# A reordered setup and three late pieces of work moved from VectorE to GpSimd in an attention and expert block

## Chip, cores and metric

One core of a Trainium2 chip runs the kernel. The metric is the device time of one execution in microseconds; lower is better.

## The reference

```python
mod = (_silu(c) @ wmod).reshape(16, 6, 1, -1)          # six modulation vectors per batch
sa, ca, ga, sb, cb, gb = (mod[:, i] for i in range(6)) # ga, gb are kept at least 0.25 away from zero
h = _layernorm(x) * (1 + ca) + sa                      # x: 16 batches x 512 rows x 128
x = x + ga * attention(h)                              # 16 heads of 8, biases, softmax over 512 keys
h = _layernorm(x) * (1 + cb) + sb                      # the second norm
scores = h @ gate_w.T                                  # 8 experts, the best 2 of each row, softmax over the 2
y = sum over the 2 experts of gating * (silu(h @ wg.T) * (h @ wu.T)) @ wd.T    # inner width 176
return x + gb * y
```

## The kernel before

**Stages.** The setup (the first 38 us) loads all of `x` into one area of SBUF, loads and turns the weights, works out the mean and the reciprocal root of every row of all 16 batches (`prm`), and prepares batch 0. Then follow 17 passes of `batch(b)`, for b = -1 to 15, each of 16 slots of 2 half slots; I call a half slot a step (0 to 31). Step for step TensorE makes a pair of score tiles (L827), VectorE takes the maximum of each row of both (L1293), and 16 steps later TensorE makes the shifted scores again (L836), ScalarE exponentiates them (L1061) and TensorE weighs the values (L854). The looks at batch 0 are steps 16 to 31 of `batch(-1)`, in which there are no exponentials yet. Last comes the expert stage: the rows, sorted by expert in DRAM (`xs_d`), are taken in 144 tiles of 128 rows, 18 tiles to a `pair`.

**Order.** Each engine runs its own program in program order, and semaphores join them. TensorE's small jobs share one PSUM bank and are put at fixed steps by `misc_at`: in a pass b, v(b+1) at step 8, hT(b+2), the turned normalised rows, at step 22, q(b+2) at step 24, shift(b+1) at step 25, k(b+2) at step 28. So in `batch(-1)` hT(1) stands at step 22, and TensorE can't pass it before GpSimd's `first_norm(1)` has written `x_n`. `first_norm(1)` needs two loads by SyncE, `x_a` and `prm_a`; the second comes from `prm_d` in DRAM, so `prm` must first have been stored there.

**The stacks.** The scores want q and k in three bfloat16 parts each. GpSimd's `split` makes the parts with four instructions per matrix (L1539 to L1545), and SyncE's `load_stack` copies each part into its places with six DMAs per matrix (L528), after the whole split.

**The setup's order.** On SyncE: constants and `x`, the three expert weights (`ffn_nat`, L472 to L476), the rows of ones (L484), then a wait for `prm` of the first four batches, its store (L489) and a wait for its landing, and only then the stacks of batch 0 (`batch(-1)`). On VectorE, `moments([0])` handles the 16 row tiles of batches 0 to 3, with Newton steps for the root; `moments([1, 2, 3])` the other 48. On TensorE and ScalarE, `ffn_weights()` turns and drains the expert weights before `batch(-1)`.

**The last batch.** After pass 15 the remaining misc jobs are run between the first 32 expert tiles by the list `LATE`: (NB, 10), which is x1(15), at tile 6; (NB, 12) at tile 8; (NB+1, 2), "where" of batch 14, at tile 12; (NB+1, 3), h2T(15), the turned second norm, at tile 17; (NB+2, 2), "where" of batch 15, at tile 31. Batch 15's second norm is done by VectorE in nine portions at tiles 9 to 17 (`last_norm`), and the row places of batches 14 and 15 by VectorE in four portions each at tiles 13 to 16 and 32 to 35 (`late_place`), with the end of it on GpSimd (`take_rows`). All other batches have both on GpSimd (`second_norm`, `place_rows`). GpSimd also issues one indirect DMA for each expert tile's result (L1703), which waits on `y_taken`, and the late scatters of h2 (L1638). SyncE loads a tile 8 tiles ahead into one of 18 slots, once the result that used the slot has landed (`y_stored`). The map of the second half of the tiles is made by VectorE from tile 32 on.

Of the kernel before, what the change touches and what calls it, by code (L numbers as in the profile page):

```python
# [99 lines left out]
NORM_AT, PLACE_AT = LATE.index((NB, 12)) + 1, (LATE.index((NB + 1, 2)) + 1, LATE.index((NB + 2, 2)) + 1)  # L100
POOL_O, POOL_ROWS, POOL_PLACE = 0, 0, (LATE.index((NB + 1, 2)) + 1, LATE.index((NB + 2, 2)) + 3)
COUNT_AT = (NB - 1, 0)
MAP_BURST = 3
NORM_STEPS, ROUTE_STEPS, PLACE_STEPS = 5, 17, 10
# [64 lines left out]
def adaln_block(nc, x, Wq, bq, Wk, bk, Wv, bv, Wo, bo, gate_w, wg, wu, wd, c, wmod,  # L169
                ident_c, tri_c, rank_c, slots_c, map_c, place_c, out):  # L170
    with ExitStack() as ctx:
# [85 lines left out]
        ln2 = sb("ln2", [P, 3, QT])  # L257
# [84 lines left out]
        prm_ready = sem("prm_ready")  # L342
        prm_stored = sem("prm_stored")
# [66 lines left out]
        N_SETUP = SETUP_FFN + len(FFN_GROUPS)  # L410

# [33 lines left out]
        def _(sp):  # L445
# [19 lines left out]
            for q in range(1, 4):  # L465
# [6 lines left out]
            sp.dma_start(ffn_nat[:, 0, :].rearrange("p (k d) -> p k d", d=D),  # L472
                         wg.rearrange("e i d -> (e i) d").rearrange("(k p) d -> p k d", p=P)).then_inc(ffn_loaded, 16)
            sp.dma_start(ffn_nat[:, 1, :].rearrange("p (k d) -> p k d", d=D),
                         wu.rearrange("e i d -> (e i) d").rearrange("(k p) d -> p k d", p=P)).then_inc(ffn_loaded, 16)
            sp.dma_start(ffn_nat[:, 2, :].rearrange("p (e i) -> p e i", e=NE),  # L476
                         wd.rearrange("e d i -> d e i")).then_inc(ffn_loaded, 16)

# [37 lines left out]
            def load_stack(i, n, d):  # L516

                b = batch_of(n, d)
                st, parts = ((q_st, q_parts), (k_st, k_parts))[i]
                if i == 0:  # L520

                    if d is None and n <= 1:
                        sp.wait_ge(ones_stacked, 64)
                    if d is None and n == NB - 1:
                        sp.wait_ge(st_ready, STEPS * (NB - 2))
                wait(sp, split_ready, lambda n: 2 * n + i + 1, n, d)
                for u, part in enumerate(PART_OF[i]):
                    sp.dma_start(st[n % 2][u:P:SIDE // DK, :, :], parts[:, part, :]).then_inc(stacked[i], 16)  # L528
# [30 lines left out]
            def batch(b, d=None):  # L559
# [8 lines left out]
                if b == -1:  # L568
                    load_x_a(1, d)
# [17 lines left out]
            sp.wait_ge(prm_ready, 3)  # L587
# [121 lines left out]
        def _(pe):  # L709
# [23 lines left out]
            def ffn_weights():  # L733
                bank = setup_bank(SETUP_MOD2)
                pe.matmul(bank[0:NB, 0:3 * D], c_t[:, :], wmod_s[:, 3 * D:6 * D], start=True, stop=True).then_inc(setup_filled, 1)
                pe.wait_ge(ffn_loaded, 48)
                for i, (w, c0, n, width) in enumerate(FFN_GROUPS):
                    bank = setup_bank(SETUP_FFN + i)
                    for m in range(n):
                        mm = pe.transpose(bank[0:width, P * m:P * (m + 1)],  # L740
                                          ffn_nat[:, w, width * (c0 + m):width * (c0 + m + 1)], ident[:, :])
                    mm.then_inc(setup_filled, 1)
# [70 lines left out]
            def slot(b, k, d=None):  # L813
# [4 lines left out]
                    for half in range(2):  # L818
# [53 lines left out]
            ffn_weights()  # L872
            pe.wait_ge(setup_drained, N_SETUP)
            pe.wait_ge(fills_done, 7)
            pe.wait_ge(more_loaded, 16 * N_MORE)
            for b in range(-1, FIRST):
# [14 lines left out]
            def turn_rows(m, q, d):  # L891

                along(pe, x_loaded[m % SLOTS], lambda q: 16 * ((PAIR * q + m) // SLOTS + 1), q, d)
                along(pe, xt_taken, lambda q: PAIR * q + m, q, d)
# [18 lines left out]
            def down(m, q, d, e):  # L913
                along(pe, hidt_taken, lambda q: PAIR * q + m + 1, q, d)
# [58 lines left out]
        def _(act):  # L973
# [17 lines left out]
            act.wait_ge(setup_filled, SETUP_MOD + 1)  # L991
            act.copy(mod[:, :, :].rearrange("p a b -> p (a b)"), ps[:, SETUP_MOD % 2, 0:3 * NB]).then_inc(setup_drained, 1)

            def ffn_weights():
                act.wait_ge(setup_filled, SETUP_MOD2 + 1)
                act.copy(mod_r[:, :, :].rearrange("p a d -> p (a d)"), ps[0:NB, SETUP_MOD2 % 2, 0:3 * D]).then_inc(setup_drained, 1)
                for i, (w, c0, n, width) in enumerate(FFN_GROUPS):
                    act.wait_ge(setup_filled, SETUP_FFN + i + 1)
                    act.copy((wd_t if w == 2 else wgu_t[:, w, :, :])[:, c0:c0 + n, :].rearrange("p k d -> p (k d)"),
                             ps[0:width, (SETUP_FFN + i) % 2, 0:P * n]).then_inc(setup_drained, 1)  # L1000

            def prm_of(n):

                return prm_a if n else prm[:, 0, :]

            def normalise_first():
# [5 lines left out]
                ins.then_inc(xn_ready, 1)  # L1012

# [32 lines left out]
            def slot(b, k, d=None):  # L1046
                    g, hh = divmod(k, GROUP)
                    s = NG * b + g
                    for half in range(2):
# [7 lines left out]
                        if 0 <= s < NS:  # L1057
                            pair_at = 2 * (hh // 2)
                            wait(act, st_ready, lambda b: STEPS * b + step + 1, b, d)
                            for side in range(2):  # L1060
                                act.activation(probs[:, g % 2, pair_at + side, S * t:S * (t + 1)],  # L1061
                                               ps[:, bank_of(EXP_BANK, side, step), :], ACT.Exp, scale=SCALE).then_inc(exps_done, 1)
                        other = misc_at(b, k, half)
# [14 lines left out]
            normalise_first()  # L1078
# [3 lines left out]
            ffn_weights()  # L1082
# [11 lines left out]
            def pair(q, d=None):  # L1094
                for m in range(PAIR):
                    i = PAIR * q + m
                    if i + 1 < NTILE:
                        along(act, xt_ready, lambda q: PAIR * q + m + 2, q, d)
                        along(act, gu_ready, lambda q: PAIR * q + m, q, d)
                        act.copy(x_t[(m + 1) % 2], ps[:, XT_BANK, 0:P]).then_inc(xt_taken, 1)  # L1100
                    if i < NTILE:
                        along(act, gu_ready, lambda q: PAIR * q + m + 1, q, d)
                        along(act, hid_ready, lambda q: PAIR * q + m - 1, q, d)
# [22 lines left out]
        def _(dve):  # L1126
# [17 lines left out]
            def moments(quarters):  # L1144

                for q in quarters:
# [602 lines left out]
```

## Time and profile before

| | us |
|---|---|
| median of the 3 runs | 1209.3 |
| lowest and highest run | 1204.02 and 1210.21 |
| the profiled execution, its own time | 1199.67 |
| the profiled execution's span | 1197.8 |
| busy: TensorE / VectorE / ScalarE / GpSimd | 1007.2 / 902.4 / 804.9 / 657.5 |
| mean granted clock of TensorE over the span | 0.966 |

The span runs from the first to the last instruction; the own time is 1.87 us longer. The busy shares are means over stages with different limits. A row of the chain or the timeline tells its start, its length and what it is; a bracket tells the idle time before it and what ended it. PE is TensorE, DVE VectorE, ACT ScalarE, POOL GpSimd, and SPq SyncE's queue.

### The profile page before, as it was taken

What the parts mean: (1) busy time and instruction counts of PE and PEld (TensorE: products, weight loads), DVE (VectorE), ACT (ScalarE), POOL (GpSimd) and SP (SyncE); (2) the same over time, 40 slices, a digit from 0 to 9 for tenths busy, and PEclk for the clock granted to TensorE, in tenths of its full rate; (3) what the DMA queues carried; (4) which work ended last, traced back from release to release, by engine and by line L of the source; (5) the groups of instructions that cost most, each with busy time, mean ns of one, the idle gap of its engine ahead of it and who ended that gap; (6) DMA issues with size and microseconds to landing.
All of it is one profiled execution on the core that took longest, in us unless ns stands there. A gap on an engine that the chain in (4) does not pass through costs nothing.

```text
span 1197.8 us, 24640 instructions
## 1 busy us (share of the span) xinstructions
PE 1007.2 (84%) x6482; PEld 413.3 (35%) x6483; DVE 902.4 (75%) x2130; ACT 804.9 (67%) x1808; POOL 657.5 (55%) x909
## 2 busy tenths in 40 slices
PE   4679999998898888888889898896887777888894
PEld 2222322322222222222223222231245555666672
DVE  7788989898898989989898898989625353355554
ACT  3278888887887878777787887886854333444440
POOL 6324164673857557484755748563465556555551
PEclk9669999999999999999999999999998899999998
DMA  7222121132212122121212212120132233244566
GB/s 247 62 63 56 32 72 51 54 97 58 79 36 81 49 65 67 39 85 36 72 49 67 74 32 83 42 58 24 42 75 76 70 78 81 81 144 143 153 210 233
DMA packets 98605, 96.33 MB, mean 80 GB/s; under 512 B 21861, under 2 KB 77778, under 8 KB 98514
## 3 DMA queue, kind: packets, MB, share of 16 engines
q1 hardware_dynamic: 89810, 77.34, 23.2%
q0 software_dynamic: 8704, 17.97, 4.5%
q8 instruction: 33, 0.54, 0.2%
q14 instruction: 58, 0.48, 0.1%
HBM read 40.91 MB, written 28.60 MB: 58 GB/s over the span
## 4 chain that ended last, share of the span: by engine, by line
PE 46%; issue 13%; DVE 13%; POOL 10%; ACT 7%; another core or an unknown queue 5%; SPq 3%; DMA 2%; DVEq 0%; POOLq 0%; ACTq 0%
PE ps L854 10%; DVE maxes L1293 8%; PE ps L827 8%; PE ps L901 6%; PE ps L836 5%; PE ps L917 5%; ACT probs L1061 5%; PE ps L909 4%; PE ps L769 2%; POOL rest L1543 2%; PE ps L761 1%; DMA q_st<-shift_l 1%; PE ps L786 1%; PE ps L765 1%
## 5 line engine op out<-in xcount | busy, mean ns | idle before, releaser
L1293 DVE TENSOR_REDUCE maxes<-ps 128x1 f32<-128x512 f32 x1024 | 649.7, 682 | 92.4 <-PE ps L827 64.7
L1061 ACT ACTIVATE probs<-ps 128x512 f32<-128x512 f32 x1024 | 558.3, 601 | 125.2 <-PE ps L836 100.7
L854 PE MATMUL ps<-probs,v_aug 128*32 128x512 f32 x2048 | 274.8, 609 | 0.8 <-ACT o_aug L1056 0.8
L827 PE MATMUL ps<-k_st,q_st 62*128 62x512 bf16 x1024 | 205.2, 397 | 75.6 <-DVE maxes L1293 70.2
L836 PE MATMUL ps<-q_st,k_st 64*128 64x512 bf16 x1024 | 198.6, 384 | 22.1 <-ACT probs L1061 11.6
L827 PEld LDWEIGHTS ps<-k_st,q_st 62*128 62x128 bf16 x1024 | 49.3, 93 | 335.4 <-DVE maxes L1293 316.0
L1471 DVE COPY probs<-ps 88x256 f32<-88x256 f32 x144 | 60.4, 420 | 135.2 <-PE ps L909 72.4
L1580 POOL TENSOR_TENSOR shift_h<-shift_n,one 16x128 bf16<-16x128 f32 x64 | 24.9, 389 | 247.6 <-ACT shift_n L1039 246.2
L901 PE MATMUL ps<-wgu_t,probs 128*128 x288 | 122.6, 509 | 31.2 <-ACT probs L1100 16.7
L1638 POOL DMA_INDIRECT xs_d<-h,rows_o x128 | 125.2, 978 | 35.9 <-issue 35.9
L1703 POOL DMA_INDIRECT ys_d<-probs,k_st x72 | 70.2, 975 | 57.7 <-ACT probs L1110 39.3
L1703 POOL DMA_INDIRECT ys_d<-probs,q_st x72 | 69.6, 967 | 55.4 <-ACT probs L1110 41.5
L917 PE MATMUL ps<-wd_t,probs 88*128 x576 | 94.4, 288 | 0.1
L1100 ACT COPY probs<-ps 128x128 f32<-128x128 f32 x143 | 37.7, 264 | 72.5 <-PE ps L895 45.3
L917 PEld LDWEIGHTS ps<-wd_t,probs 88*128 88x128 f32 x576 | 79.6, 200 | 2.8 <-issue 0.4
L854 PEld LDWEIGHTS ps<-probs,v_aug 128*32 128x32 f32 x2048 | 40.4, 108 | 91.9 <-issue 84.4
L909 PE MATMUL ps<-ident,probs 128*88 128x128 f32 x288 | 58.7, 287 | 15.9 <-DVE probs L1475 12.0
L836 PEld LDWEIGHTS ps<-q_st,k_st 64*128 64x128 bf16 x1024 | 51.2, 94 | 49.4 <-ACT probs L1061 20.5
L1589 POOL TENSOR_TENSOR o_n<-o_s,o_rs 128x128 f32<-128x128 f32 x64 | 26.2, 410 | 70.7 <-DVE o_rs L1190 67.4
L901 PEld LDWEIGHTS ps<-wgu_t,probs 128*128 128x128 f32 x288 | 45.4, 198 | 39.2 <-issue 38.8
L1475 DVE TENSOR_TENSOR probs<-probs,ps 128x176 f32<-128x176 f32 x144 | 46.9, 326 | 14.2 <-ACT probs L1104 13.0
L1110 ACT ACTIVATE probs<-ps,k_st 128x128 f32<-128x128 f32 x72 | 26.5, 368 | 43.6 <-PE ps L917 31.2
(244 smaller groups left out, 1259.7 us busy)
## 6 DMA issues: line engine op xcount, KB each, us to landing
q_st<-q_parts SPq DMA_DIRECT2D x96, 128.0 KB, 2.4
k_st<-k_parts SPq DMA_DIRECT2D x96, 128.0 KB
probs<-ys_d SPq DMA_DIRECT2D x24, 256.0 KB, 3.9
q_st<-xs_d SPq DMA_DIRECT2D x72, 65.0 KB
k_st<-xs_d SPq DMA_DIRECT2D x72, 65.0 KB
probs<-L_attn_x SPq DMA_DIRECT2D x4, 1024.0 KB, 8.5
x_r<-L_attn_x SPq DMA_DIRECT2D x16, 256.0 KB
x_d<-x_s SPq DMA_DIRECT2D x16, 256.0 KB
```

The lines of the kernel that those rows point to most:

```text
L827: mm = pe.matmul(ps[:, bank_of(SCORE_BANK, side, step), :], q_st[bs % 2][rows, js, P * t:P * (t + 1)], k_st[bs % 2][rows, js, :], start=Tr ...
L836: mm = pe.matmul(ps[:, bank_of(EXP_BANK, side, step), :], k_st[b % 2][rows, j, P * t:P * (t + 1)], q_st[b % 2][rows, j, :], start=True, st ...
L854: mm = pe.matmul(ps[VW * i:VW * (i + 1), PV_BANK, :], v_aug[bp % 2][:, hh, GROUP * gp + i, :], probs[:, gp % 2, i, S * hh:S * (hh + 1)], s ...
L901: pe.matmul(ps[:, GU_BANK + m % 2, 0:2 * INTER].rearrange("p (a h) -> p a h", a=2), x_t[m % 2], wgu_t[:, :, :, :].rearrange("p a c h -> p ...
L909: mm = pe.transpose(ps[0:HALF, HT_BANK, P * i:P * (i + 1)], hid[m % 2][:, HALF * i:HALF * (i + 1)], ident[:, :])
L917: mm = pe.matmul(ps[:, Y_BANK + m % 2, 0:D], hid_t[m % 2][:, P * i:P * (i + 1)], wd_t[:, bass.ds(e * 2 + i, 1), :].rearrange("p a d -> p ( ...
L1061: act.activation(probs[:, g % 2, pair_at + side, S * t:S * (t + 1)], ps[:, bank_of(EXP_BANK, side, step), :], ACT.Exp, scale=SCALE).then_i ...
L1293: dve.tensor_reduce(maxes[g % 2][:, side, hh // 2, tile:tile + 1], ps[:, bank_of(SCORE_BANK, side, step), :], AX.X, ALU.max).then_inc(maxe ...
L1471: dve.tensor_copy(hid_t[(m - 1) % 2], ps[0:HALF, HT_BANK, 0:2 * P]).then_inc(hidt_taken, 1)
L1475: dve.tensor_tensor(hid[m % 2], silu[m % 2], ps[:, GU_BANK + m % 2, INTER:2 * INTER], ALU.mult).then_inc(hid_ready, 1)
L1638: pool.indirect_dma_start(xs_d, bass.IndirectOffsetOnAxis(ap=rows_o[:, v:v + 1], axis=0), h2[n % 2][:, v // QT, v % QT, :], None).then_inc ...
L1703: pool.indirect_dma_start(ys_d, bass.IndirectOffsetOnAxis(ap=x_in[m % SLOTS][:, D + 1:XW].bitcast(U32), axis=0), y_out[m % SLOTS], None).t ...
```

## The change

1. **Stacks by parts.** For batch 0, `load_stack` sends each part as soon as it exists, two parts of each matrix before the split is complete. The DMAs are the same twelve.
2. **Order of the setup.** SyncE no longer issues the expert weights (ScalarE does, after batch 0's k), and stores `prm` after batch 0's stacks. Turning and draining the expert weights becomes one group per step, at steps 20 to 29 of `batch(-1)`, in the banks of the exponentials.
3. **First moments.** VectorE works out batch 0 alone first (4 tiles, `first_moments`), then only the statistics of the others (`x_stats`). The 60 reciprocal roots of the other batches go to GpSimd in one instruction with `pow`, after batch 0's splits (`roots_of_all`). The store of `prm`, and behind it the load of `x_a` and `prm_a`, waits for them.
4. **Late work.** `last_norm`, `late_place` and `take_rows` go; GpSimd runs `second_norm(15)` at tile 7 and `place_rows` of batches 14 and 15 at tiles 13 and 34.
5. **Waits.** Of the expert stage's waits, six that another wait implies are dropped (two each on ScalarE and VectorE, two on TensorE, of which one stays for the last tile).

```diff
+POOL_O, POOL_ROWS, POOL_NORM, POOL_PLACE = 0, 0, LATE.index((NB, 12)) - 1, (LATE.index((NB + 1, 2)) + 1, LATE.index((NB + 2, 2)) + 3)
...
+        FFN_AT = 2 * NG * GROUP - AHEAD_STEPS + 4
...
         @block.sync
...
-            sp.dma_start(ffn_nat[:, 0, :].rearrange("p (k d) -> p k d", d=D),
-                         wg.rearrange("e i d -> (e i) d").rearrange("(k p) d -> p k d", p=P)).then_inc(ffn_loaded, 16)
...
+                if d is None and n == 0:
+                    for made, part in enumerate((2, 1) if i else (0, 1)):
+                        sp.wait_ge(pool_step, 3 * i + made + 1)
+                        for u in range(STACK_DMAS):
+                            if PART_OF[i][u] == part:
+                                sp.dma_start(st[0][u:P:SIDE // DK, :, :], parts[:, part, :]).then_inc(stacked[i], 16)
                 wait(sp, split_ready, lambda n: 2 * n + i + 1, n, d)
                 for u, part in enumerate(PART_OF[i]):
-                    sp.dma_start(st[n % 2][u:P:SIDE // DK, :, :], parts[:, part, :]).then_inc(stacked[i], 16)
+                    if d is not None or n or part == (0 if i else 2):
+                        sp.dma_start(st[n % 2][u:P:SIDE // DK, :, :], parts[:, part, :]).then_inc(stacked[i], 16)
...
                 if b == -1:
+                    sp.wait_ge(prm_ready, 3)
+                    sp.wait_ge(root_step, ROOT_STEPS)
+                    store_prm(slice(0, EARLY))
+                    sp.wait_ge(prm_stored, 16)
                     load_x_a(1, d)
...
-            sp.wait_ge(prm_ready, 2)
-            store_prm(slice(0, EARLY))
-            sp.wait_ge(prm_stored, 16)
             batch(-1)
...
         @block.tensor
...
+                        if b == -1 and 0 <= step - FFN_AT < len(FFN_GROUPS):
+                            turn_ffn_weights(step - FFN_AT)
                         misc_steps(b, k, half, d)
...
         @block.vector
...
-            settled(moments([0]))
+            first_moments().then_inc(prm_ready, 1)
+            x_stats(range(1, 3)).then_inc(x_stats_done, 1)
...
             dve.tensor_scalar(prm[:, :, CA], mod[:, 1, :], 1.0, None, ALU.add).then_inc(prm_ready, 1)
+            x_stats(range(3, NB)).then_inc(x_stats_done, 1)
...
-            settled(moments([1, 2, 3]))
...
-                        along(dve, y_ready, lambda q: PAIR * q + m - 2, q, d)
-                        along(dve, hidt_ready, lambda q: PAIR * q + m - 1, q, d)
-                    if 0 <= i - NORM_AT < 9:
-                        last_norm(i - NORM_AT)
-                    for n, first in zip((NB - 2, NB - 1), PLACE_AT):
-                        if 0 <= i - first < 4:
-                            late_place(n, i - first)
...
         @block.gpsimd
...
+            def roots_of_all():
+
+                spread_out = lambda v: v.rearrange("p (b t) -> p b t", t=QT)
+                late = slice(QT, NT)
+                rstd, nmr = prm[:, 1:NB, RSTD:RSTD + QT], prm[:, 1:NB, NMR:NMR + QT]
+                pool.wait_ge(x_stats_done, 2)
+                pool.tensor_tensor(rs4[:, 0, late], mv[:, late, 1], eps[:, :].to_broadcast([P, NT - QT]), ALU.add).then_inc(root_step, 1)
+                pool.wait_ge(root_step, 1)
+                pool.tensor_tensor(rs4[:, 1, late], rs4[:, 0, late], minus_half[:, :].to_broadcast([P, NT - QT]), ALU.pow).then_inc(root_step, 1)
+                pool.wait_ge(root_step, 2)
+                pool.tensor_tensor(rstd, spread_out(rs4[:, 1, late]), one[:, :].unsqueeze(2).to_broadcast([P, NB - 1, QT]), ALU.mult)
+                pool.tensor_tensor(rs4[:, 2, late], mv[:, late, 0], rs4[:, 1, late], ALU.mult).then_inc(root_step, 1)
+                pool.wait_ge(root_step, 3)
+                pool.tensor_tensor(nmr, blank[:, 0:1].unsqueeze(2).to_broadcast([P, NB - 1, QT]), spread_out(rs4[:, 2, late]), ALU.subtract
+                                   ).then_inc(root_step, 1)
+
             split("q", 0, None)
             split("k", 0, None)
+            roots_of_all()
...
+                    if i == POOL_NORM:
+                        second_norm(NB - 1, None)
                     for n, first in zip((NB - 2, NB - 1), POOL_PLACE):
                         if i == first:
-                            take_rows(n)
+                            place_rows(n, None)
```

## Rows read from the trace of the kernel before

**Rows 1.** Windows: us; busy PE, PEld, DVE, ACT, POOL; clock; DMA share; GB/s.

```profile
0.00:37.80 37.80, 17.94 (x70) 10.50 (x71) 26.52 (x172) 13.58 (x30) 20.40 (x30) 1.00 0.78 236
...
62.20:78.00 15.80, 13.13 (x53) 4.03 (x57) 13.05 (x21) 10.98 (x21) 2.01 (x4) 0.50 0.31 90
...
884.00:1000.00 116.00, 87.95 (x470) 64.52 (x468) 50.55 (x190) 47.75 (x153) 66.19 (x74) 0.90 0.28 74
```

**Rows 2.** The chain that ended last, its part in the setup: start, us, what.

```profile
12.60 5.98 SPq L474
...
24.37 3.79 DMA prm_d<-prm
...
34.65 0.61 SPq L528
35.30 2.40 DMA k_st<-k_parts
...
38.34 3.16 DVE maxes L1293 x5
```

**Rows 3.** Timeline of the setup.

```profile
7.33 3.19 DVE L1149 BATCH_NORM_STATS2 probs<-probs 128x6 f32<-128x128 f32 x16 [6.48 <-DMA probs<-L_attn_x]
...
10.56 1.17 DVE L1152 BATCH_NORM_AGGREGATE mv<-probs 128x2 f32<-128x6 f32 x16
...
14.69 0.18 DVE L1176 TENSOR_SCALAR prm<-mod 128x16 f32<-128x16 f32 x1
...
20.14 0.29 POOL L1529 CAST trib<-tri 128x128 bf16<-128x128 f32 x1 [8.64 <-DMA place<-place_c]
...
21.54 1.03 POOL L1539 TENSOR_TENSOR q_parts<-q,one 128x512 bf16<-128x512 f32 x1 [0.83 <-ACT q L1021]
...
29.57 1.20 POOL L1545 TENSOR_TENSOR k_parts<-rest,k_parts 128x512 bf16<-128x512 f32 x1
...
35.09 0.28 DVE L1170 TENSOR_TENSOR row_s<-probs 16x128 f32<-16x128 f32 x1
...
35.95 0.59 SPq L496 DMA_DIRECT2D x_a<-L_attn_x  x1
...
39.20 1.04 POOL L1552 TENSOR_TENSOR x_n<-x_a,prm_a 128x512 f32<-128x512 f32 x1 [8.43 <-DMA prm_a<-prm_d]
...
46.28 1.11 PE L754 MATMUL ps<-ident,x_n 128*128 128x128 f32 x4
```

**Rows 4.** Groups of GpSimd's instructions, whole span: busy, mean ns, idle before.

```profile
L1571 POOL TENSOR_TENSOR h<-h,row 128x512 f32<-128x512 f32 x15 | 17.8, 1185 | 1.2
...
L1567 POOL TENSOR_TENSOR ln<-ln,minus_half 128x4 f32<-128x4 f32 x15 | 15.6, 1041 | 0.0
...
L1564 POOL TENSOR_TENSOR ln<-mv_b,eps 128x4 f32<-128x4 f32 x15 | 3.0, 201 | 0.0
```

**Rows 5.** Timeline, TensorE: the weights being turned, and two steps of looks.

```profile
31.15 3.06 PE L740 MATMUL ps<-ident,probs 128*128 128x128 f32 x19 [0.24 <-ACT wgu_t L999]
...
39.08 0.39 PE L827 MATMUL ps<-k_st,q_st 62*128 62x512 bf16 x2 [0.85 <-DVE maxes L1293]
...
44.34 0.61 PE L827 MATMUL ps<-k_st,q_st 62*128 62x512 bf16 x2 [0.79 <-DVE maxes L1293]
```

**Rows 6.** DMA issues: KB each, median us from issue to landing.

```profile
probs<-L_ffn_wu SPq DMA_DIRECT2D x1, 704.0 KB, 11.6
```

**Rows 7.** Groups of VectorE's instructions from 909 to 925 us.

```profile
L1415 DVE TENSOR_TENSOR h<-x_s,mv_b 128x512 f32<-128x512 f32 x1 | 0.7, 682 | 0.0
...
L1421 DVE TENSOR_TENSOR ln<-ln 128x4 f32<-128x4 f32 x3 | 0.5, 163 | 0.1
```

**Rows 8.** Timeline of the late tiles: TensorE's h2T(15).

```profile
925.44 0.63 PE L783 MATMUL ps<-ident,h 128*128 128x128 f32 x4 [1.08 <-DVE h L1434]
```

**Rows 9.** Waits from 880 us to the end, TensorE: us in total, times, longest.

```profile
PE ps L901 <- issue: 11.3, 13, 3.1
```

**Rows 10.** Waits of SyncE's queue from 880 to 1000 us, the same columns.

```profile
SPq L614 <- DMA ys_d<-probs,q_st: 20.2, 9, 4.1
```

More of the change, by code:

```diff
@@ L342, in adaln_block @@
         prm_ready = sem("prm_ready")
+        x_stats_done = sem("x_stats_done")
+        root_step = sem("root_step")
         prm_stored = sem("prm_stored")
@@ L731, in _, with second_modulation, turn_ffn_weights @@
             mm.then_inc(setup_filled, 1)
-            def ffn_weights():
+            def second_modulation():
                 bank = setup_bank(SETUP_MOD2)
                 pe.matmul(bank[0:NB, 0:3 * D], c_t[:, :], wmod_s[:, 3 * D:6 * D], start=True, stop=True).then_inc(setup_filled, 1)
[L736 to L742, printed above, removed]
+            def turn_ffn_weights(i):
+                w, c0, n, width = FFN_GROUPS[i]
+                if i == 0:
+                    pe.wait_ge(ffn_loaded, 48)
+                if i >= 2:
+                    pe.wait_ge(setup_drained, SETUP_FFN + i - 1)
+                for m in range(n):
+                    mm = pe.transpose(ps[0:width, EXP_BANK + i % 2, P * m:P * (m + 1)],
+                                      ffn_nat[:, w, width * (c0 + m):width * (c0 + m + 1)], ident[:, :])
+                mm.then_inc(setup_filled, 1)
             pe.wait_ge(setup_drained, SETUP_MOD + 1)
@@ L870, in _ @@
             misc_step("k", 0, 0, None)
-            ffn_weights()
-            pe.wait_ge(setup_drained, N_SETUP)
+            second_modulation()
+            pe.wait_ge(setup_drained, SETUP_MOD2 + 1)
             pe.wait_ge(fills_done, 7)
             pe.wait_ge(more_loaded, 16 * N_MORE)
-            for b in range(-1, FIRST):
+            batch(-1)
+            pe.wait_ge(setup_drained, N_SETUP)
+            for b in range(FIRST):
                 batch(b)
@@ L913, in down @@
             def down(m, q, d, e):
[L914 removed]
+                if PAIR * q + m == NTILE - 1:
+                    pe.wait_ge(hidt_taken, NTILE)
                 along(pe, y_taken, lambda q: PAIR * q + m - 1, q, d)
@@ L990, in _ @@
             act.copy(c_t[:, :], bank[:, NE:NE + NB]).then_inc(setup_drained, 1)
[L991 to L1004, printed above, removed]
             def normalise_first():
@@ L1062, in slot @@
                                                ps[:, bank_of(EXP_BANK, side, step), :], ACT.Exp, scale=SCALE).then_inc(exps_done, 1)
+                        if b == -1 and 0 <= step - FFN_AT < len(FFN_GROUPS):
+                            drain_ffn_weights(step - FFN_AT)
                         other = misc_at(b, k, half)
@@ L1081, in _ @@
             misc_drain("k", 0, None)
-            ffn_weights()
+            second_modulation()
+            load_ffn_weights()
             for b in range(-1, FIRST):
```

130 lines of the change are left out of this document (38 added, 92 removed).

## The prediction

> **What bounds the kernel now.** I read the windows first, one per stage. In the first 37.8 us TensorE is busy for 17.9 us and VectorE for 26.5, but the DMA engines for 0.78 of the time: no engine is the bound, an order of events is. In the late tiles (884 to 1000 us) TensorE is busy for 88 of 116 us, VectorE for 51, GpSimd for 66 [rows 1]. From 78 to 884 us nothing is changed: what happens before shifts it as a block.
>
> Then the chain of waits. In the setup it runs through SyncE's queue: the issue of the second expert weight takes 5.98 us, later comes the landing of `prm`, 3.79 us, then the twelve stack DMAs at 0.61 us each, the last issued at 34.65, and 2.40 us for its landing. VectorE's first maximum is at 38.34 [rows 2]. All of that is behind work that the first score doesn't need. The timeline shows who was ready when: GpSimd's splits run from 21.54 to 30.77, VectorE has finished its setup at 35.37, `x_n` of batch 1 is begun at 39.20, and TensorE turns it (hT(1)) at 46.28 [rows 3]. hT(1) is the second gate to watch: in the steps before it TensorE waits for VectorE's maxima [rows 5], so `x_n`, done at 39.20 + 2 x 1.04 + 0.1 = 41.4, had 4.9 us to spare.
>
> **The first gate: when the looks start.** VectorE in the new order: statistics of 4 tiles from 7.33 instead of 16. From the rows one tile costs 3.19/16 = 0.20 and 1.17/16 = 0.07, so 12 fewer tiles save 3.3 us [rows 3]. ScalarE's h_t and q follow some 2.9 us earlier (they then stand behind the modulation), q at about 18.6. But GpSimd can't split before its three casts, and these wait for `place`, landed at 20.14, behind 4 MB of x [rows 3]. Without the expert weights' traffic in front it may land up to 2 us earlier; I take 18.7, casts to 19.3, and the splits' 30.77 - 21.54 = 9.2 us end at 28.5. The last part is one DMA: 0.61 and a landing of 2.40 [rows 2] give 31.6. VectorE in turn has 60 tiles at 0.27 = 16.4 us around the modulation, then the gates and the rows; counted through, the 52 tiles after L1176 (now 14.2, was 14.87) end at 28.5 and the rest, about 3.6 us, at 32.1. So the looks' first maximum is at 32.3: 6.0 us earlier than 38.34. If `place` lands no earlier, or the expert weights slow the stack DMAs, it is 4.2 earlier.
>
> **The second gate: `x_n` of batch 1.** `prm` now waits for `roots_of_all` on GpSimd, after the splits and after all statistics, so from 28.5. Its five instructions handle 60 elements per partition. Four of them are plain: 4 elements cost 0.20 us and 512 cost 1.04 [rows 3, 4], so 60 some 0.30, together 1.2. The fifth is the power. No row has one of 60 elements; the nearest is `ln` to the power of `minus_half`, with 4 elements, at 1041 ns, where the plain addition with 4 elements costs 201 [rows 4]. The excess is 0.84 us. Either it is a fixed price, and 60 elements cost 0.30 + 0.84 = 1.1 us; or it is a price per element, 0.21 us each, and 60 cost 12.8. I take the second: a plain 512-element instruction costs 1.04 to 1.19 us [rows 3, 4], so fixed costs on this engine are near 0.2 and the rest is elements, and nothing in the rows is a fixed 0.84. So the roots end at 28.5 + 1.2 + 12.8 = 42.5. Then the store of `prm` lands 3.8 later (3.79 in [rows 2]) at 46.3; from the issue of `x_a` to `first_norm` took 39.20 - 35.95 = 3.25 [rows 3], 49.6; the norm itself 2.2, so hT(1) is at 51.8 instead of 46.28: **5.5 us later**. The looks started at 32.3 reach step 22 about 8.4 us later (37.8 to 46.28 before), near 40.5, and TensorE, which is in order, then waits 11 us there; behind it wait the scores of step 23 and with them VectorE. What the first gate gave is used up. With the fixed price the roots end at 30.9 and `x_n` at 40.2, in time, and the 6.0 us stay.
>
> [...]
>
> **The weights turned among the looks.** Before, the ten groups lay under the stacks' transfer, which hid them. One group takes 3.06/19 x 4 = 0.64 us at the clock granted then [rows 5]. In a step of looks TensorE is busy 0.61 us and waits 0.79 for VectorE [rows 5]. A group of 0.64 fits in the gap of an ordinary step; at half clock up to 1.3, which adds 0.5. In steps 24, 25 and 28 q, shift and k already fill the gap, so the whole group counts. Ten groups: between 3 x 0.64 = 1.9 and 7 x 0.5 + 3 x 1.3 = 7.4; I take 2.5, near the low end since maxima of the next step overlap, and 2.0 where the first groups lie in the wait at hT(1). The weights themselves are issued by ScalarE from about 22.6 on; the one with the longest way took 11.6 us to land [rows 6], in a full queue, and its 5.98 us of issue [rows 2] belong to that queue too. So they are there by about 36 and at the latest, with as long an issue again, near 40; step 20 begins at 31.8 + 4 x 1.40 = 37.4.
>
> **The clock.** The granted clock is at 0.50 from 62.2 to 78 [rows 1], and one look pair takes 0.61 instead of 0.39 [rows 5], which with the waits behind them gives 1.40 against 1.24 us from step to step. More work in steps 20 to 29 may bring the full clock some ten steps sooner: ten steps at 0.15 and a shorter v(1) are 2.4 us. Or nothing: I take 1.0 less.
>
> The Trainium skill ("TensorE: Matmul & The Clock Gate", Part 4) says that transposes don't count as busy for the clock. By it this term is 0 and the sum 1 us higher; the rows of before can't decide it.
>
> **Late work.** VectorE loses 5 instructions of 0.68 us, 11 small ones of 0.16 and their waits [rows 7]: 5.2 us, and 2 x 1.4 of places. Only what stands in TensorE's way counts: h2T waits 1.08 us for the norm [rows 8], and the chain runs through VectorE's norm portions for about 1 us more. Gain between 0 and 3; I take 1.5, and 0.3 for the places of batch 15. GpSimd takes on 0.2 + 3 x 1.04 + 3 x 1.19 = 6.9 us [rows 3, 4] at tile 7 and twice 11 small ones, 2.6 us, for places. Queued behind it are the results of tiles 7 to 12, thus `y_stored`, thus SyncE's loads. SyncE does wait for these landings [rows 10], but a tile's load then serves a tile 18 further on, at 2 us each (144 tiles in 288 us) 36 us away: hidden; without that cover it would cost up to 6.9.
>
> **The dropped waits.** They are implied, so only their dispatch goes. Below: nothing. Above: the 11.3 us that L901 waited for nothing visible [rows 9]. I take 0.7, near nothing, as all of them lie behind an instruction that still runs.
>
> **Sum.** +5.5 + 2.0 - 1.0 - 1.5 - 0.3 - 0.7 = +4.0 us on the profiled execution's own 1199.67, so 1203.7, a ratio of 1.0033. That execution is 9.6 us faster than the median of the runs; with the same ratio the median of 1209.3 becomes **1213.3 us**.
>
> **Rivals.**
> - *The power is cheap.* Fixed price or less; hT(1) is no gate. -6.0 + 2.5 - 1.0 - 2.5 = -7.0: 1202.3 (with clock and late work at their better ends -11, 1198). For it: one operation's row says nothing of its slope. Against it: no fixed cost of that size elsewhere. This ends on the other side, faster; it decides as soon as 60 elements cost under some 2 us.
> - *In between*: a power of 6 to 8 us, hT(1) about where it was: -2 to 0, so 1208. The setup then doesn't get shorter in effect, which is also "the change doesn't do what it says".
> - *The turned weights cost their upper end*, clock at half all through, no gain in the late tiles: 5.5 + 7.4 - 0.5 = +12: 1221. Its point is the half clock in steps 23 to 29; the 0.50 after 40 us speaks for it, the slack of 0.79 against.
>
> **Chances.** Forecast 0.45, cheap power 0.32, in between 0.10, dear weights 0.13. The range is 1199 to 1219: it takes in all of the forecast's own (1209 to 1218) and most of the first rival's. About 0.5%, 6 us, is what a measurement of this kernel can tell from no change. Faster by more: most of the cheap power, 0.30. Slower by more: 0.3 of the forecast and most of the last rival, 0.24. Within: 0.46.
>
> **What would show it.** In the profile after: the power's row with 60 elements (12.8 us or about 1.1); first maximum near 32.3; hT(1) near 51.8 with TensorE idle before it; ten groups of transposes in steps 20 to 29 and the steps 24, 25, 28 longer; the granted clock's return after 78 or earlier; h2T(15) without a wait for VectorE. I am wrong if the power is short, if the expert weights land after 40, or if the stack DMAs take much over 2.4 us to land beside them.

## The result: slower by 0.66%, and the profile after

| | before | after |
|---|---|---|
| median, us (12 runs each) | 1209.56 | 1216.75 |
| lowest and highest | 1204.02, 1213.04 | 1211.79, 1223.23 |
| ratio after / before, 95% interval | | 1.0066 [1.0043, 1.0088] |
| profiled execution's own time / span | 1199.67 / 1197.8 | 1212.05 / 1210.0 |
| VectorE's 1st / 33rd / 65th maximum | 38.34 / 62.92 / 87.53 | 39.10 / 64.39 / 88.33 |
| the 385th / 513th / 641st / 769th | 335.32 / 438.98 / 542.00 / 647.55 | 335.79 / 442.31 / 548.94 / 656.65 |
| the 993rd maximum | 826.29 | 839.04 |

The last three lines of the table are starts of `maxes` rows, 64 to a batch, two to a step; 1 to 32 are made in `batch(-1)`, and the 65th is the first of batch 1. They divide the loss by place. Up to the 65th after has lost 0.8 us, which is within what single traces of the same setup differ by (the 65th maximum lay between 87.5 and 88.4 us in before and experiments 2 to 4, and between 86.9 and 88.3 in after and experiments 1, 5 and 10). The 385th is still only 0.5 late. Then it loses 2.2 to 3.7 us with each line more: 3.3, 6.9, 9.1 and, at the 993rd, 12.8. One turn of the loop over the batches (`Fori`) is 128 maxima. So nearly all of the loss lies where the change edits nothing.

The windows of after, with the columns of [rows 1]; the first three answer to its three, the last is new:

```profile
0.00:37.80 37.80, 10.84 (x32) 5.39 (x33) 24.98 (x159) 7.94 (x20) 28.23 (x32) 0.85 0.81 232
62.20:78.00 15.80, 11.63 (x49) 3.86 (x51) 13.74 (x22) 10.82 (x20) 5.03 (x6) 0.57 0.42 118
884.00:1000.00 116.00, 89.01 (x503) 60.98 (x501) 44.45 (x155) 50.05 (x152) 77.32 (x108) 0.91 0.28 74
54.10:64.40 10.30, 7.85 (x42) 3.07 (x41) 8.74 (x16) 6.14 (x10) 7.55 (x9) 1.00 0.15 18
```

The late tiles show the moved work as meant: VectorE 44.5 us instead of 50.6, GpSimd 77.3 instead of 66.2. TensorE is as busy as before, 89.0 and 88.0. (The window is the same stretch of time; after is some 12 us further back in its work there.) TensorE's clock was at 1.00 from 54.1 to 64.4, where before had half clock (0.50 in all of 45 to 65 us). Ahead of that after has the worse clock: with the weights no longer turned in the setup, TensorE stands idle for 13.1 us before the first pair of looks, the granted clock is at 0.50 from 30 us on, and the first pairs take 0.61 us, where the first two of before took 0.39 [rows 5].

The chain of waits of after in the setup (start, us, what) answers to [rows 2]:

```profile
12.13 7.87 DMA place<-place_c
...
20.06 0.29 POOL trib L1489
...
30.20 9.96 POOL probs L1630
...
41.23 3.05 DMA prm_d<-prm
...
44.70 2.67 DMA prm_a<-prm_d
```

SyncE's issue of the expert weights is gone from it; GpSimd's power (L1630) stands in it with 9.96 us. `place` landed at 20.0, no earlier than before [rows 3].

The timeline of after, answering to [rows 3] and [rows 5]: the weights' issue, the power, the first pair of looks and its maximum, the first groups of turned weights, `x_n`, hT(1), and two steps at full clock. The addition just before the power has the same 60 elements:

```profile
23.61 0.44 ACTq L1020 DMA_DIRECT2D probs<-L_ffn_wg  x1
24.09 0.76 ACTq L1022 DMA_DIRECT2D probs<-L_ffn_wu  x1
24.88 2.70 ACTq L1024 DMA_DIRECT2D probs<-L_ffn_wd  x1
29.84 0.28 POOL L1628 TENSOR_TENSOR probs<-mv,eps 128x60 f32<-128x60 f32 x1
30.20 9.95 POOL L1630 TENSOR_TENSOR probs<-probs,minus_half 128x60 f32<-128x60 f32 x1
38.38 0.61 PE L835 MATMUL ps<-k_st,q_st 62*128 62x512 bf16 x2 [13.10 <-DMA k_st<-k_parts]
44.59 1.12 PE L748 MATMUL ps<-ident,probs 128*128 128x128 f32 x4
46.17 1.12 PE L748 MATMUL ps<-ident,probs 128*128 128x128 f32 x4
47.43 1.04 POOL L1512 TENSOR_TENSOR x_n<-x_a,prm_a 128x512 f32<-128x512 f32 x1 [6.28 <-DMA prm_a<-prm_d]
49.74 1.09 PE L762 MATMUL ps<-ident,x_n 128*128 128x128 f32 x4 [1.07 <-POOL x_n L1514]
56.42 0.64 PE L748 MATMUL ps<-ident,probs 128*88 128x128 f32 x4
57.29 0.39 PE L835 MATMUL ps<-k_st,q_st 62*128 62x512 bf16 x2 [0.23 <-DVE maxes L1319]
```

The splits ended at 29.9 and the last stack DMA was issued by 30.4, but TensorE's first pair came at 38.38: that landing took 8 us, where it took 2.40 before [rows 2]. The expert weights were in flight beside it, as the DMA issues of after show (KB, median us to landing; [rows 6] had 11.6 for `ffn_wu`):

```profile
probs<-L_ffn_wg ACTq DMA_DIRECT2D x1, 704.0 KB, 5.6
probs<-L_ffn_wu ACTq DMA_DIRECT2D x1, 704.0 KB, 10.4
probs<-L_ffn_wd ACTq DMA_DIRECT2D x1, 704.0 KB, 13.9
```

Now the place of the loss, VectorE's timeline at the first end of a turn of the loop, before:

```profile
359.06 1.27 DVE L1293 TENSOR_REDUCE maxes<-ps 128x1 f32<-128x512 f32 x2
360.26 0.16 DVE L1255 RECIPROCAL odds<-odds 128x4 f32<-128x4 f32 x1
360.35 2.45 DVE L1293 TENSOR_REDUCE maxes<-ps 128x1 f32<-128x512 f32 x4
```

and after:

```profile
359.55 1.27 DVE L1319 TENSOR_REDUCE maxes<-ps 128x1 f32<-128x512 f32 x2
360.75 0.16 DVE L1281 RECIPROCAL odds<-odds 128x4 f32<-128x4 f32 x1
363.33 1.29 DVE L1319 TENSOR_REDUCE maxes<-ps 128x1 f32<-128x512 f32 x2 [2.42 <-issue]
...
469.81 1.29 DVE L1319 TENSOR_REDUCE maxes<-ps 128x1 f32<-128x512 f32 x2 [2.38 <-issue]
...
576.43 1.29 DVE L1319 TENSOR_REDUCE maxes<-ps 128x1 f32<-128x512 f32 x2 [2.38 <-issue]
...
684.17 1.29 DVE L1319 TENSOR_REDUCE maxes<-ps 128x1 f32<-128x512 f32 x2 [2.41 <-issue]
```

"issue" is idle time that nothing in the profile accounts for. Over 2 us of it stand at each of the four jumps back of after and at none of before. From VectorE's branch to the next instruction of its loop's head the raw records give 0.29 to 0.34 us before and 3.32 to 3.36 us after. The same step on the other engines is as before: TensorE 0.27, GpSimd 0.3, SyncE 0.3, ScalarE 2.4 to 2.6 before and 2.5 to 2.8 after. The page of the profile has one more sign, the queue that brings instructions (packets, MB, share of the 16 DMA engines' time), before and then after:

```profile
q14 instruction: 58, 0.48, 0.1%
```

```profile
q14 instruction: 74, 0.61, 0.2%
```

And the change did alter one thing of VectorE's loop: its first instruction is the 570th that the trace records for VectorE, where it was the 585th, since `moments` became shorter. The loop itself is the same 336. I took from this the theory that the jump back is dear because of where the loop's code lies. Below, 585 and 570 and their like stand for this place.

### The profile page after: what moved, and what is told of

The parts are those of the page before. It is cut to its first block, busy times and chain, and to the rows that moved or that the text cites. A ratio compares the mean times of both kernels' runs of the same rounds, so it can differ in the third digit from the quotient of the medians.

```text
span 1210.0 us, 23779 instructions
## 1 busy us (share of the span) xinstructions
PE 1008.7 (83%) x6482; PEld 415.8 (34%) x6483; DVE 900.5 (74%) x2085; ACT 805.8 (67%) x1808; POOL 678.7 (56%) x937
## 4 chain that ended last, share of the span: by engine, by line
PE 47%; DVE 13%; issue 12%; POOL 12%; ACT 6%; another core or an unknown queue 4%; DMA 3%; SPq 1%; POOLq 0%; DVEq 0%; ACTq 0%
PE ps L864 11%; DVE maxes L1319 9%; PE ps L835 8%; PE ps L912 6%; PE ps L929 5%; PE ps L844 5%; ACT probs L1084 4%; PE ps L920 3%; POOL rest L1503 2%; PE ps L777 2%; PE ps L769 1%; PE ps L906 1%; PE ps L794 1%; DMA q_st<-shift_l 1%
## 5 line engine op out<-in xcount | busy, mean ns | idle before, releaser
L864 PE MATMUL ps<-probs,v_aug 128*32 128x512 f32 x2048 | 277.8, 615 | 0.8 <-ACT o_aug L1079 0.8
L1134 ACT ACTIVATE probs<-ps,q_st 128x128 f32<-128x128 f32 x72 | 26.6, 369 | 45.8 <-PE ps L929 34.3
```

Source lines behind the costliest of these rows:

```text
L864: mm = pe.matmul(ps[VW * i:VW * (i + 1), PV_BANK, :], v_aug[bp % 2][:, hh, GROUP * gp + i, :], probs[:, gp % 2, i, S * hh:S * (hh + 1)], s ...
```

## The experiments

All ratios are to runs of the kernel before on the same chip. The same kernel before had medians of 1209.6, 1216.0, 1217.9 and 1211.1 us on the four occasions, so only ratios are compared. Where two experiments ran on different chips, as 1 and 5 did, their difference also holds what the chips make of it, which experiments 8 and 11 suggest can be over 0.5%.

**1. Fifteen instructions more.** The kernel after, with, between VectorE's last setup instruction and its first maximum, where it is idle:

```diff
+            for i in range(15):
+                dve.memset(pad[:, i:i + 1], 0.0)
             dve.wait_ge(more_loaded, 16 * N_MORE)
```

> The kernel after, with 15 one-element memsets more on VectorE between the end of its setup (33.3 us) and the first maximum (39.1), where it is idle: its loop then begins as many instructions into its program as in the kernel before. Theory A (VectorE's jump back at the end of the loop over the batches costs 3.3 us instead of 0.3 because of where its code lies): the four jumps back cost 0.3 us again, the maxima of pass 13 come about 11 us earlier than in the kernel after, and the time is about 1205 to 1207, a ratio of 0.996 to 0.998 to the kernel before. Rival B (the losses at the four places come from what else the new kernel does, such as DMA traffic or the clock): the memsets change nothing, 1217, ratio 1.006.

Measured: 0.9987 [0.9959, 1.0016]. The jumps take 0.29 to 0.34 us, the instruction queue moves 54 packets, and VectorE passes the place like this:

```profile
361.50 0.16 DVE L1284 RECIPROCAL odds<-odds 128x4 f32<-128x4 f32 x1
361.59 2.45 DVE L1322 TENSOR_REDUCE maxes<-ps 128x1 f32<-128x512 f32 x4
```

Against after (1.0066) that is a factor of 0.992, some 9.5 us, with an uncertainty of 4. In the traces of before and after the four stretches of 32 maxima that hold a jump say the same: after's took 2.5, 2.5, 1.5 and 2.5 us longer than before's, 8.9 in all. Fifteen instructions that do nothing make up for the whole loss, as far as the interval tells. Theory A stands. The other 3 of the 12.0 us that after's trace loses from the 65th maximum to the 993rd lie in other stretches.

Two parts of the expectation missed: the ratio is just above the 0.996 to 0.998, and the 993rd maximum came at 834.2, 5 us earlier than in after's trace, not 11. This trace lost time in other places, 2.8 us of it in the stretch from the 737th. It shows in VectorE's waits from 300 to 800 us (total, times, longest) that the profile puts down to "remote", a release for which it names no instruction of the core; before and then this run:

```profile
DVE maxes L1293 <- remote: 4.1, 2, 2.1
```

```profile
DVE maxes L1322 <- remote: 15.8, 10, 2.2
```

After has 4.1 us of them, like before, experiment 2 has 14.2. They follow neither the change nor the place of the loop, and what they are isn't shown.

**2. The loss without the change.** The kernel before, with 113 memsets at VectorE's very beginning:

```diff
             settled(dve.memset(before[:, :], 0.0))
+            for i in range(113):
+                dve.memset(pad[:, i:i + 1], 0.0)
```

> The kernel before, with 113 one-element memsets on VectorE at its very beginning, where it waits for x until 7.3 us. A transfer of instructions that the profile shows has 8192 bytes, 128 instructions of 64 bytes if they have that size; 113 more is then the same place within such a block as 15 fewer. Theory A with that modulus: the four jumps back of VectorE cost 3.3 us each, and the time rises by about 11 to 12 us, ratio 1.009, with nothing else of the change made. If it is the distance from the start of the program that counts, or the content: jumps of 0.3, and a ratio within 1.002.

Measured: 1.0137 [1.0096, 1.0177]; four jumps of 3.33 to 3.39 us; 80 packets; and the same row as in after:

```profile
366.10 1.29 DVE L1296 TENSOR_REDUCE maxes<-ps 128x1 f32<-128x512 f32 x2 [2.45 <-issue]
```

The first maximum was at 37.99, so the memsets themselves cost nothing. So the place of the code alone makes such a loss, with nothing of the change in the kernel. It came out above the expected 1.009; the four jumps account for about 10 us of some 17, and the cause of the rest stays open.

**3. The late part alone.** The kernel before with second norm and places on GpSimd:

```diff
-                    if 0 <= i - NORM_AT < 9:
-                        last_norm(i - NORM_AT)
...
-                            take_rows(n)
+                    if i == POOL_NORM:
+                        second_norm(NB - 1, None)
...
+                            place_rows(n, None)
```

> The kernel before, with the late part of the change alone: second norm of batch 15 and the places of batches 14 and 15 on GpSimd. VectorE's code up to its loop is that of before, so both theories of the loop expect nothing there. My prediction gave this part 1.8 us less: 1207.5, ratio 0.9985. From the two traces (the last result is stored 3 us earlier relative to the last maximum) this part and the dropped waits together give 3 us. Rival: GpSimd's longer work at tile 7 holds back the results' DMAs and costs up to 6.9 us, ratio 1.005.

Measured: 1.0032 [1.0009, 1.0056]. TensorE's wait of 1.08 us at h2T [rows 8] is gone, yet the kernel is slower. These are TensorE's waits for the turned rows of a tile from 880 us to the end (total, times, longest), here and then in before, where [rows 9] has the one on "issue":

```profile
PE ps L900 <- ACT probs L1099: 19.0, 20, 4.9
PE ps L900 <- issue: 11.1, 13, 2.1
```

```profile
PE ps L901 <- ACT probs L1100: 16.7, 14, 3.8
```

They add up to 30.1 us here and to 28.0 before; h2T is no longer among them.

**4. The dropped waits alone.** In the kernel before, for instance

```diff
-                        along(dve, y_ready, lambda q: PAIR * q + m - 2, q, d)
```

and the other five.

> The kernel before, with the dropped waits of the expert stage alone. My prediction: 0.7 us less, ratio 0.9994. Rival: they were what TensorE, ScalarE and VectorE spent their dispatch on in each of the 144 tiles, and the 3 us that the expert stage gained come from here: ratio 0.9975.

Measured: 0.9993 [0.9968, 1.0017]. The middle is my 0.7 us, but the interval tells it neither from nothing nor from the rival's 0.9975.

**5. The late part undone** in the kernel of experiment 1 (the diff of 3 the other way).

> The kernel after with the 15 memsets, and with the late part undone: batch 15's second norm and both batches' places are on VectorE again. Theory A (the late part on GpSimd costs what the kernel before with that part alone showed, 0.32%, since it delays the results of tiles 8 to 12 and the places of batch 15): ratio to the kernel before 0.9955, 4 us less than with the 15 memsets alone (0.9987). Rival (my prediction: the late part gives 1.8 us): ratio 1.0002.

Measured: 1.0016 [0.9984, 1.0048]. This leans the other way than experiment 3: without the late part it is slower by 0.29%, with an uncertainty of 0.43 and on another chip than experiment 1.

**6. The roots in two parts**, on experiment 1:

```diff
                     first_norm(b + 2, d)
+                if b == -1:
+                    roots(1, NEAR, NB)
...
-            roots_of_all()
+            roots(0, 1, NEAR)
```

The first call, `roots(0, 1, NEAR)`, takes batches 1 to 3, and SyncE stores `prm` behind it; the other 12 batches follow after GpSimd's first norm of batch 1.

> The kernel after with the 15 memsets, and with the roots of batches 1 to 3 (12 elements) first, the store of prm behind them; the other 48 elements come after GpSimd's first norm of batch 1. By the slope of the two rows (4 elements 1.04 us, 60 elements 9.95) the first power takes 2.3 us, the roots end at 33.4, prm lands at 37.2, x_n is begun at 40.5 and hT(1) stands at 42.7 or, if the first maximum stays at 38.6 to 39.1, at step 22 of the looks, near 47.5, with no wait for x_n. Two-gates theory: the gain is only what hT(1) waited, 1 to 2 us, ratio 0.9975. Rival (the power was the one gate of the setup): 7 us, ratio 0.993.

The power with 12 and with 48 elements, and `x_n`:

```profile
30.24 2.32 POOL L1638 TENSOR_TENSOR probs<-probs,minus_half 128x12 f32<-128x12 f32 x1
...
42.99 1.04 POOL L1517 TENSOR_TENSOR x_n<-x_a,prm_a 128x512 f32<-128x512 f32 x1 [9.61 <-DMA prm_a<-prm_d]
...
45.45 8.02 POOL L1638 TENSOR_TENSOR probs<-probs,minus_half 128x48 f32<-128x48 f32 x1
...
48.24 1.06 PE L765 MATMUL ps<-ident,x_n 128*128 128x128 f32 x4
```

`x_n` is 4.4 us earlier than in after, though 2.5 later than expected (beside the weights the store of `prm` took 5.9 us to land, not 3.8); hT(1) is only 1.5 earlier, and without a wait; 65th maximum 86.04 instead of 87.32 in experiment 1. Ratio 0.9963 [0.993, 0.9995], 0.24% below experiment 1 with an uncertainty of 0.43. The 1.3 us fit the 1 to 2 of the two-gates theory and not the rival's 7, though single traces of one setup differ by as much; hT(1) has no wait left, so the looks' start is the next gate.

**7. The weights later**, on experiment 1:

```diff
             def load_ffn_weights():
+                act.wait_ge(split_ready, 2)
...
-        FFN_AT = 2 * NG * GROUP - AHEAD_STEPS + 4
+        FFN_AT = 2 * NG * GROUP - AHEAD_STEPS + 6
```

> The kernel after with the 15 memsets, with the expert weights issued by ScalarE only when k's split is complete (about 29.5), and their turning in steps 22 to 31 instead of 20 to 29. If the weights' traffic held up the last stack DMA (8 us instead of 2.4), it lands at about 32.5 and the first maximum stands at 32.5 to 33.5 instead of 38.6; hT(1) stays at 49 to 50, where TensorE now waits for some 8 us, and the time stays as with the memsets alone, ratio 0.9975 to 1.0. Rival: the stack DMAs are slow for another reason, first maximum at 38 to 39.

```profile
29.96 0.44 ACTq L1022 DMA_DIRECT2D probs<-L_ffn_wg  x1
...
34.47 0.61 PE L836 MATMUL ps<-k_st,q_st 62*128 62x512 bf16 x2 [8.98 <-DMA k_st<-k_parts]
...
49.04 1.09 PE L763 MATMUL ps<-ident,x_n 128*128 128x128 f32 x4 [4.45 <-POOL x_n L1518]
```

With the weights issued 6.4 us later (and turned two steps later) the first maximum is at 35.18, 3.4 to 3.9 earlier, so it was their traffic that held up the last stack. I had expected 32.5 to 33.5: the DMA still takes 4 us beside the weights' beginning. hT(1) stays at 49 us as foreseen, with a wait of 4.45 us instead of some 8, and the gain is lost: ratio 1.0022 [0.9993, 1.0051].

**8. Both.**

> Both edits of the two kernels before this one, with the 15 memsets. Two-gates theory: first maximum near 33, hT(1) near 43 with a wait of 1 to 3 us, the maximum of the next batch 6 us earlier than with the memsets alone: ratio 0.9935 to 0.995. Rival: contention or the half clock takes it back: ratio as the better of the two, 0.9975.

```profile
34.75 0.61 PE L838 MATMUL ps<-k_st,q_st 62*128 62x512 bf16 x2 [9.53 <-DMA k_st<-k_parts]
...
44.65 1.06 PE L765 MATMUL ps<-ident,x_n 128*128 128x128 f32 x4
```

The 65th maximum is at 83.51: 3.8 us earlier than in experiment 1 and 4.0 earlier than before, where each edit alone gave -1.3 and +0.9, and more than single traces of one setup differ by. Ratio 0.9958 [0.9927, 0.9989]: faster than both kernels, since its interval lies below 1 and after's above. Against experiment 1 the ratio is lower by 0.29% with an uncertainty of 0.42, so the gain of the two edits is shown by the trace and not by the times.

**9. ScalarE's jump.** Experiment 8 with 40 small copies at ScalarE's beginning:

```diff
+            act.wait_ge(norm_consts, 2)
+            for i in range(40):
+                act.copy(pad_a[:, i:i + 1], eps[:, :])
             act.wait_ge(consts_loaded, 16 * N_CONSTS)
```

> The kernel with the split roots and the later weights, and 40 one-element copies more on ScalarE at its very beginning, where it waits for constants until 9.4 us. ScalarE's jumps back cost 2.4 to 2.8 us in every kernel so far, its loop beginning 418 instructions into its program, VectorE's at 585 cost 0.3. Theory A (where the code lies sets the price on any engine): at 458 the price may fall to 0.3; as ScalarE has slack there, the time moves by under 0.1%, ratio 0.995 to 0.9958. Rival: the price of ScalarE's jump is its own and stays at 2.5; same ratio. Neither expects over 0.2% from it.

ScalarE's jumps fell from 2.4 to 2.8 us to 0.24 to 0.26, and the page shows

```profile
q14 instruction: 36, 0.29, 0.1%
```

So the place of the code sets the price on ScalarE too. In the trace's records its loop begins at 465 here and at 424 in after and experiment 8 (the expectation's 458 and 418 are 7 and 6 too low). Ratio 0.988 [0.9838, 0.9921], much better than expected; experiment 11, on the same chip and without the copies, has nearly the same, so the copies need not be the reason. As it also has the late part undone, it doesn't rule them out.

**10. How far the cheap place reaches.** Experiment 1 with 60 memsets instead of 15, and 20 copies on ScalarE.

> The kernel after with 60 memsets on VectorE instead of 15 (loop at 630 instead of 585) and 20 copies on ScalarE (438 instead of 418), to see how far the cheap place of VectorE's loop reaches. One look. Theory A with blocks of 128 instructions: 630 is phase 118 of its block, and 570 and 698, the dear ones, both phase 58; if phases from 73 up are cheap, the jumps cost 0.3 and the maxima of pass 13 come as with 15 memsets. If only a narrow range is cheap: 3.3 each.

Four jumps of 3.32 to 3.45 us, 74 packets (1220.9 us in one run), ScalarE's, at 445 in the records, still 2.4 to 2.8. Of the expectation's two cases it is the second, the narrow range. So VectorE's loop is cheap at 577 (experiment 12) and 585, dear at 570, 630 and 698; ScalarE's is cheap at 465, dear at 414 (experiment 12), 420 (before), 424 and 445. 577, 585 and 465 are 65, 73 and 81 above a multiple of 128, and 570 and 698 both 58, which would suit blocks of 128 with borders between 61 and 65 and between 81 and 118; but the rule itself stays open.

**11. Experiment 8 with the late part undone.**

> The kernel with the split roots and the later weights, and with the late part undone (batch 15's second norm and the places on VectorE). A second look at the late part after two that disagree: on GpSimd it cost 0.32% in the kernel before, and undoing it cost 0.29% in the kernel after with memsets. If it costs: ratio 0.993; if it gives what I predicted (1.8 us): 0.9973; if it is nothing measurable: within 0.1% of 0.9958.

Measured: 0.9894 [0.9854, 0.9935], against 0.988 for experiment 9. A third look at the late part, again not telling it from nothing, and with the 40 copies of experiment 9 as a second difference. Experiments 8, 9 and 11 have nearly the same setup (65th maximum 83.51, 83.66, 83.64), yet 8, on another chip, gained 0.4% and these two 1.1 to 1.2. The three versions are faster than before by between 0.1 and 1.6%. The chip is the one difference that both 9 and 11 have from 8; that it is the cause isn't shown.

**12. No turning at all.** Experiment 1 without `turn_ffn_weights` and its drains, so that the experts' output is left out, with 7 memsets; one run, of 1208.4 us:

> The kernel after without the turning of the expert weights (they are loaded but not turned; the turned tiles hold zeros, so the output of the experts is left out), and with 7 memsets on VectorE instead of 15 (loop at 577). One look, to be read in the setup and at the first jump back. My prediction's terms (turning +2.0, clock -1.0): first maximum unchanged at 38.6 to 39.1, the maximum that opens the looks at batch 1 (the 65th) about 1 us earlier than with 15 memsets (87.3), and the granted clock at half until near 78. By the rule that transposes don't count as busy for the clock the full clock would come back at 54 as with them, and the 65th maximum 2 us earlier. Jumps at 577: 3.3 us if the border lies between 577 and 585, else 0.3.

```profile
47.18 0.61 PE L836 MATMUL ps<-k_st,q_st 62*128 62x512 bf16 x2 [0.79 <-DVE maxes L1318]
49.23 1.09 PE L763 MATMUL ps<-ident,x_n 128*128 128x128 f32 x4 [1.44 <-POOL x_n L1515]
...
52.18 2.07 PE L765 MATMUL ps<-h_t,w_t 128*128 128x512 f32 x2
```

The pair stays at 0.61 us in all 16 steps of looks, and q takes 2.07. From the 1st to the 33rd maximum it takes 26.50 us, where experiment 1 with the ten groups takes 23.76, after 25.29 and before 24.58. Turning the weights there makes that stretch 1.2 to 2.7 us shorter, not longer (from the 1st to the 65th, 50.8 us here against 49.2 in after and 48.8 in experiment 1): at half clock a step with a group took 1.58 us instead of 1.40, 0.18 more, and after three (experiment 1) or five (after) of them TensorE ran at full clock, with steps of 1.20 and q in 1.0 us. The half clock lasted as I had expected, with pairs of 0.61 up to 79.5 us, but the 65th maximum was 3 us later than in experiment 1 (90.27), where I had expected it 1 us earlier and the other rule 2; the jumps at 577 cost 0.30.

## Where the prediction was right and wrong

The time, 1216.75, lies in the range of 1199 to 1219, and the sign is the forecast's, but that is luck: the size is twice the forecast, 1.0066 instead of 1.0033 (I gave "slower by over 0.5%" 0.24), and it comes from something that the prediction doesn't have, while the loss that it does have, in the setup, didn't come. Term by term, on the profiled executions:

| step | predicted, us | measured, us |
|---|---|---|
| the power, 60 elements | 12.8 | 9.95 |
| first maximum | 32.3 (-6.0) | 39.10 (+0.8) |
| hT(1) | 51.8 (+5.5) | 49.74 (+3.5) |
| turned weights and clock | +2.0 - 1.0 | -1.2 (after against experiment 12), -2.7 (experiment 1 against 12) |
| the setup in all (65th maximum) | +6.5 | +0.8 |
| late work and places | -1.8 | not told from nothing |
| dropped waits | -0.7 | -0.8 [-3.9, +2.1] |
| VectorE's four jumps back | not in the sum | +9 to +10 |

- **The power.** Price per element instead of fixed price was the right choice between the ends, and the first rival fell with it. The size was over a quarter too high because I charged all of the excess to the slope: 4, 12, 48 and 60 elements took 1.04, 2.32, 8.02 and 9.95 us, which is 0.40 + 0.159 per element. The Trainium skill ("GPSIMD Engine Reference", section 3.1) puts `tensor_tensor` on this engine at about 2.6 cycles per element, measured on an addition. The rows show that this figure doesn't carry over to the power: 9.95 us, against 0.28 for the addition of 60 elements just before it.
- **The first gate** is the step that failed in the setup: "0.61 and a landing of 2.40 give 31.6". The last stack landed after 8 us, beside 2.1 MB of weights that the change had moved next to it. That is some 5.5 of the 6.8 us by which the first maximum missed; most of the others are `place`, which landed at 20.0 and not at 18.7, so that the splits ended at 29.9. Of my own warnings ("if the stack DMAs take much over 2.4 us") this one came true, and experiment 7 shows the cause. Even so it cost little, since hT(1) was the second gate: in experiment 7 the looks began 3.4 us earlier and the 65th maximum was no earlier.
- **hT(1)** was late and waited for, by 1.07 us, not 11, because the looks themselves came later.
- **Weights and clock.** I had the cost of a group in a gap nearly right (0.18 against my 0.25 mean) and the gain of the clock far too small. With the first groups the full clock came at 54 us instead of 78; I had allowed ten steps at 0.15, but one q or k at half clock takes 1.0 us longer, and both lie in that stretch. I also left out that the idle time before the looks would start them at half clock. The Trainium skill ("TensorE: Matmul & The Clock Gate", Part 4) says that transposes in TensorE's transpose mode don't count as busy in the same way. By that, experiments 1 and 12 should have had the same clock. They didn't: from 50 us on a pair took 0.39 us with the groups and 0.61 without, so the rule doesn't fit these transposes.
- **The late part.** TensorE's wait at h2T went, as predicted. What that is worth wasn't settled: on GpSimd it costs 0.32% (experiment 3), or gives 0.29% (1 against 5), or 0.14% (9 against 11), with uncertainties of 0.24, 0.43 and 0.58. That the moved norm held back the results of tiles 8 to 12 was argued and isn't shown.
- **What was missing.** I had looked from 78 to 884 us for edits, found none, and wrote that this part "shifts as a block". It shifted by 0.8 us and then stretched at four places. Experiments 1, 2 and 10 show that the number of VectorE's instructions ahead of the loop sets this, whatever they do. So the step that failed is "From 78 to 884 us nothing is changed: what happens before shifts it as a block", a term put at nothing where 9 to 10 us were lost. No row of before has VectorE's price at another place, but the jumps of ScalarE, 2.4 to 2.6 us each, stand in that same trace: one engine's jump was dear and another's cheap, and I didn't ask why.

So the sum came near for a wrong reason: a setup 6 us better than forecast and a loop 9 to 10 us worse.

## What to carry to other kernels

If a change adds or removes instructions ahead of a hardware loop, compare each engine's idle time at the loop's jump back before and after; rows that end in "<-issue" at the same place of each turn, and the count of the instruction queue, show it, and a few idle memsets are the test and, here, the cure. When two waits end close together, as here the last stack and hT(1), an edit to one alone may give next to nothing (-1.3 and +0.9 us at the 65th maximum); both together gave -3.8. A transfer moved out of one queue's way is still traffic beside whatever is landing then.

## What the runs showed of the hardware

- A jump back of VectorE or ScalarE costs either 0.24 to 0.34 us or 2.4 to 3.5 us, by the position of the loop's code in that engine's stream: VectorE 0.3 at 577 and 585, 3.3 to 3.45 at 570, 630 and 698; ScalarE 0.25 at 465, 2.4 to 2.8 at 414, 420, 424 and 445. The dear ones come with more packets on the instruction queue: 54 to 58 with VectorE's cheap, 74 to 80 with it dear, 36 with both engines cheap. VectorE's dear jump lengthened its stretch of 32 maxima by 1.5 to 2.5 us (after against before).
- The last stack of 128 KB took 2.40 us to land in before, 4 us with the 2.1 MB of weights issued in the same moment (experiment 7), and 8 us with them issued some 6 us ahead (after).
- The clock row can mislead: in experiment 12 it shows 1.00 for the whole of 30 to 60 us, where the pair took 0.61 and q 2.07, the durations that belong to 0.50 elsewhere. The durations of a known instruction decide.

```profile
30.00:50.00 20.00, 5.02 (x18) 1.00 0.56 124
50.00:60.00 10.00, 7.21 (x19) 1.00 0.10 10
```

Those are the windows of experiment 12 (us, TensorE busy, clock, DMA share, GB/s).
